# Pair interactions in four chunks of 128 rows in place of three, with another order of TensorE's steps

## The diff under test

The pairs take four chunks of 128 rows (`CHUNKS`), so `SHORT` goes from 12 to 16 columns that are copied straight, and `LONG` from 14 to 10 columns that go through `stage`. A tile is moved by 3 transfers in place of 8; ScalarE issues 1 of the last tile's in place of 3. Rows of `folded` are left that nothing writes, so GpSimd clears it with one memset ahead of its first gather, and the first two spreads wait for it. `w_folded` grows by a quarter. In `ORDER` most grams move up, three quarters of a2 stand ahead of t17, and b2 and c2 ahead of a3.

```diff
--- before.py
+++ after.py
@@ -67,15 +67,14 @@
 RUN = TILE // STRIPS
 GROUP_TILES = TILE // GROUP
 GRAM_BUFS = 4
-CHUNKS = 3
+CHUNKS = 4
 QS = 4
 SHORT = QS * CHUNKS
 LONG = NJ - SHORT
 
 
 
-PARTS = [(1, 6, 26, 0, 3, 24, 0), (2, 9, 16, 0, 3, 21, 0), (2, 25, 7, 0, 3, 21, 16), (0, 3, 20, 0, 3, 18, 0),
-         (3, 12, 20, 0, 3, 15, 0), (0, 23, 9, 0, 2, 13, 0), (0, 23, 4, 2, 1, 13, 9), (0, 27, 5, 2, 1, 14, 9)]
+PARTS = [(2, 12, 20, 0, 2, 17, 0), (0, 4, 26, 0, 4, 23, 0), (1, 8, 24, 0, 4, 19, 0)]
 H1, H2 = 512, 256
 M1, M2 = H1 // 128, H2 // 128
 
@@ -106,14 +105,14 @@
 
 
 ORDER = """
-t0 t1 t2 g0 t3 t4 g1 t5 g2 g3 t6 t7 g4 g5 t8 g6 g7 t9 t10 a0/0 a0/1 g8 t11 a0/2 a0/3 g9 t12 b0
-a1/0 t13 a1/1 a1/2 g10 c0 t14 a1/3 g11 t15 b1 g12 c1 t16 g13 g14 t17 a2/0 g15 a2/1 a2/2 a2/3 d3 b2
-a3/0 a3/1 a3/2 a3/3 c2
+t0 t1 t2 g0 t3 t4 g1 t5 g2 g3 t6 t7 g4 g5 t8 g6 g7 t9 a0/0 a0/1 t10 g8 a0/2 a0/3 t11 g9 b0 t12
+g10 c0 a1/0 a1/1 t13 g11 a1/2 a1/3 t14 g12 b1 t15 g13 c1 t16 g14 a2/0 a2/1 a2/2 t17 a2/3 g15 b2
+c2 d3 a3/0 a3/1 a3/2 a3/3
 """
 STEPS = {"d": "dense", "t": "turn", "g": "gram", "a": "layer1", "b": "layer2", "c": "layer3"}
 
 SCHEDULE = [(STEPS[x[0]], *map(int, x[1:].split("/")), 0)[:3] for x in ORDER.split()]
-ACT_PARTS = 3
+ACT_PARTS = 1
 EARLY_TURNS = (5, 6)
 WD_AFTER = 9
 
@@ -192,6 +191,7 @@
         spread = [sem("spread_v"), sem("spread_a")]
         s_fold = [sem(f"s_fold{t}") for t in range(TILES)]
         s_fold_act = sem("s_fold_act")
+        folded_clear = sem("folded_clear")
         wd_ready = sem("wd_ready")
         l1_ready = sem("l1_ready")
         h1_placed = sem("h1_placed")
@@ -248,6 +248,7 @@
 
         @block.gpsimd
         def _(pool):
+            pool.memset(folded[:], 0.0).then_inc(folded_clear, 1)
             pool.wait_ge(idx_ready, 1)
             for m in range(GATHERS):
                 pool.indirect_dma_start(out=rows[:, m, :], out_offset=None, in_=store[:, :],
@@ -266,6 +267,8 @@
 
             eng.wait_ge(gram_ready, v + 1)
             t = v // GROUP_TILES
+            if v < 2:
+                eng.wait_ge(folded_clear, 1)
             if t >= 2:
                 eng.wait_ge(s_fold[t - 2], 16 * len(PARTS))
             e = int(g0 > 0) if v == GROUPS - 1 else v % 2
```

## The computation

```python
combined = jnp.concatenate([dense_features[:, None, :], sparse_features], axis=1)   # (512, 27, 128)
interactions = jnp.einsum('bnd,bmd->bnm', combined, combined)
interactions_flat = interactions[:, _TRIU_I, _TRIU_J]                               # 351 pairs
z = jnp.concatenate([dense_features, interactions_flat], axis=1)
h = jnp.concatenate([z, r_dense_features], axis=1)
h = jnp.maximum(h @ W_top1 + b_top1, 0.0)       # 607 x 512
h = jnp.maximum(h @ W_top2 + b_top2, 0.0)       # 512 x 256
y = h @ W_top3                                  # 256 x 1
```

## The kernel as it stood

| | |
|---|---|
| time, median of 3 runs | 120.89 us (120.68 to 121.87) |
| profiled execution: time, span | 122.03 us, 120.2 us |
| PE busy | 88.4 us (74%) |
| PEld busy | 74.7 us (62%) |
| VectorE (DVE) busy | 65.9 us (55%) |
| ScalarE (ACT) busy | 66.2 us (55%) |
| GpSimd (POOL) busy | 74.1 us (62%) |
| chain that ended last | POOL 60%, issue 19%, PE 9%, DMA 5% |

### Profiler output for the unedited kernel

The page is one execution under the profiler, slowest core; times in us unless marked ns, Lnnn a source line. Parts: engine busy times, 40 slices in busy tenths (PEclk is TensorE's granted clock), DMA queues, the critical chain, the costliest instruction groups (busy, mean ns, idle before and its releaser), DMA issues.

```text
span 120.2 us, 3454 instructions
## 1 busy us (share of the span) xinstructions
PE 88.4 (74%) x1432; PEld 74.7 (62%) x1432; DVE 65.9 (55%) x181; ACT 66.2 (55%) x145; POOL 74.1 (62%) x76
## 2 busy tenths in 40 slices
PE   0009999999999979386434996849528972999992
PEld 0007888666888857264333985848419761998980
DVE  0078879888988549944970302990310279370322
ACT  5069799999999656792009917003099300463111
POOL 0777878777877776777767777776777760000000
PEclk9999999999999999985555589999995897559999
DMA  2999999999999421233212322221212311011000
GB/s 63 235 232 254 247 285 248 241 238 232 256 274 398 162 71 44 72 78 71 66 44 67 83 68 56 49 64 45 64 50 69 94 46 27 0 29 30 0 0 1
DMA packets 6869, 13.98 MB, mean 116 GB/s; under 512 B 2353, under 2 KB 3037, under 8 KB 6854
## 3 DMA queue, kind: packets, MB, share of 16 engines
q1 hardware_dynamic: 4465, 8.97, 28.9%
q0 software_dynamic: 2304, 4.72, 15.5%
q10 hardware_dynamic: 85, 0.08, 0.3%
HBM read 13.16 MB, written 0.00 MB: 109 GB/s over the span
## 4 chain that ended last, share of the span: by engine, by line
POOL 60%; issue 19%; PE 9%; DMA 5%; ACT 2%; ACTq 1%; POOLq 1%; DVE 1%
POOL rows L253 60%; DMA rows<-store,idx_sb 3%; PE ps_gram L466 2%; PE ps_mlp L489 2%; DMA idx_parts<-idx 2%; PE ps_turn L563 1%; ACTq L213 1%; PE ps_mlp L466 1%; ACT folded L292 1%; POOLq L123 1%; PE ps_gram L456 1%; ACT stage L292 1%; PE ps_mlp L570 1%; PE ps_mlp L496 0%; PE ps_mlp L462 0%
## 5 line engine op out<-in xcount | busy, mean ns | idle before, releaser
L253 POOL DMA_INDIRECT rows<-store,idx_sb x72 | 73.9, 1026 | 24.5 <-issue 21.7
L511 PE MATMUL ps_mlp<-hot,hi 125*128 125x512 f32 x64 | 18.0, 427 | 9.3 <-ACT hi L292 8.8
L439 PE MATMUL ps_turn<-ident,rows 128*128 128x128 f32 x72 | 13.4, 314 | 14.5 <-DMA rows<-store,idx_sb 14.5
L372 DVE TENSOR_SCALAR hot<-bid,row_sb 125x512 fp32r<-125x512 int32 x48 | 19.8, 480 | 3.2 <-DMA bid<-lookup_ids 2.9
L292 ACT ACTIVATE fields_t<-ps_turn 128x64 f32<-128x64 f32 (+7 forms) x16 | 10.8, 783 | 19.5 <-PE ps_turn L439 19.4
L511 PEld LDWEIGHTS ps_mlp<-hot,hi 125*128 125x128 f32 x64 | 12.5, 205 | 13.1 <-ACT hi L292 8.8
L456 PE MATMUL ps_gram<-fields_t 128*27 128x26 f32 x1024 | 15.8, 200 | 5.6 <-DVE fields_t L262 3.5
L439 PEld LDWEIGHTS ps_turn<-ident,rows 128*128 128x128 f32 x72 | 9.0, 156 | 16.9 <-issue 13.7
L456 PEld LDWEIGHTS ps_gram<-fields_t 128*27 128x27 f32 x1024 | 12.9, 113 | 9.3 <-DVE fields_t L262 3.6
L515 PE MATMUL ps_mlp<-hot,lo 125*128 125x512 f32 x64 | 15.9, 390 | 0.0
L262 DVE COPY fields_t<-ps_turn 128x512 f32<-128x512 f32 (+7 forms) x16 | 10.5, 728 | 9.0 <-PE ps_turn L439 9.0
(11 more groups left out here) (32 smaller groups left out, 60.9 us busy)
## 6 DMA issues: line engine op xcount, KB each, us to landing
tab<-tbl SPq DMA_DIRECT2D x8, 448.0 KB
bid<-lookup_ids SPq DMA_DIRECT2D x8, 256.0 KB, 6.7
rows<-store,idx_sb POOLq DMA_INDIRECT x72, 7.1
w_folded_sb<-w_folded SPq DMA_DIRECT2D x1, 768.0 KB, 10.3
w_sb<-w SPq DMA_DIRECT2D x1, 512.0 KB, 9.4
tab<-tbl SPq DMA_DIRECT2D x8, 52.0 KB
dense_sb<-dense_t SPq DMA_DIRECT2D x1, 256.0 KB, 10.7
wd<-w_dense_a SPq DMA_DIRECT2D x1, 256.0 KB, 7.6
```

What stands on the lines that cost most here:

```text
L253: pool.indirect_dma_start(out=rows[:, m, :], out_offset=None, in_=store[:, :], in_offset=bass.IndirectOffsetOnAxis(ap=idx_sb[:, m:m + 1], ...
L372: nc.vector.tensor_scalar(hot[:, k % 2, c, :], bid[0:VP, k % LOADS, :], row_sb[:, c:c + 1], None, ALU.is_equal).then_inc(hot_v, 1)
L439: last = nc.tensor.transpose(ps_turn[:, n % 2, i:i + BLOCKS, :], rows[:, m, :], ident[:])
L511: nc.tensor.matmul(ps_mlp[:, k % 2, :], hi[:, k % 2, c, :], hot[:, k % 2, c, :], start=(c == 0), stop=False)
```

## Timing with the edit

New time over old: 1.0858, so slower.

The changed kernel took 131.53 us (median of 4 runs, 131.22 to 132.85) against 121.38 us for the kernel before beside it: a ratio of 1.0858, interval 1.0754 to 1.0963. It is 8.6% slower. The medians in this document are over all executions of a kernel, while the ratios leave out the slow ones, such as the profiled one of before. The profiled execution of the changed kernel took 131.54 us, with a span of 129.7 us; that of before took 122.03 us, with a span of 120.2.

The account below looks back on a forecast made before the run. It took the kernel's end to be bound first by the gathers, then by one chain. Last-tile layer 1 starting 1.9 us earlier, less 0.9 for passes, plus 0.5, gave about 1.5 us gained: 119.4 us, range 118.1 to 122.0.

Parts of the forecast that it names:

- the start of the sum: Tile 2's three quarters of layer 1 run 99.3 to near 102.8 us; last turn near 103.3, last grams near 105.1.
- What bounds the kernel: End of the kernel: bound first by the gathers, the last landing at 101.7 us with TensorE idle 2.28, then by one chain.
- strongest way to slower: Clock already halved when the three quarters run: they take 7 us, turn slips to 106.5, kernel about 123; no separate chance.
- 1.5 for end and chunks together: Whole change: 1.9 us from an earlier last-tile layer 1, less 0.9 for passes, plus 0.5, about 1.5 us gained.
- Two terms of the sum: Last turn near 103.3 and grams near 105.1 us; last tile's layer 1 starts 1.9 us earlier, last transfer landing near 110.2.
- Layer 1 of the last tile: Last tile: starts 1.9 us earlier, then eight passes more take back 0.9 us.
- The memset: Start, on GpSimd: 2048 numbers fit its first 2.83 idle us; twice the estimated length delays gathers 1.3 us, kernel about 121.
- the copies: VectorE's and ScalarE's copies go at about 1 ns an element.

## Looking back

### Why the prediction was wrong

- **The main cause.** The change makes several of the later grams follow directly on the turn whose copy they need, and moves g13 ahead of t16. The engines take their work in the order in which it is written, so VectorE spread g13 for 5 us before it copied t16; TensorE stood idle 5.61 us for that copy, and its clock fell to 0.50 behind the gap. With g13 alone put behind t16 again the kernel took 123.89 us in place of 131.53. With the rest of the order between t9 and g13 put back as well, it took 120.46 us. With that one step (g13 ahead of t16) moved in the kernel of before and nothing else, that kernel took 4.2% longer (125.8 us). The Trainium skill, "TensorE: Matmul & The Clock Gate", section "Architectural detail: the array is 16× 32×32, not 1× 128×128", says of ScalarE and VectorE that they are strict first in, first out; the trace agrees: the copy of a bank that was turned at 102.2 us started at 106.63, behind the spread and one short copy of 0.28 us.
- **The step that failed** is the start of the sum: that the three quarters of a2 start "from 99.3" and "the last grams end near 105.1, as before". I took g14's start over from the old trace and followed the new order on TensorE alone. But the same list orders VectorE's and ScalarE's work. With g13 ahead of c1 and t16, VectorE's list read spread, copy, where it had read copy, spread. g14 started at 107.86 us, and the last turn, forecast to be done near 103.3, began at 114.03.
- **What bounds the kernel** I named rightly for the kernel before (the gathers, then a chain), and wrongly took to hold after. TensorE waited 14.5 us for gathers before and 1.4 us after. These waits were slack that the old order, with other work between a turn and its gram, kept; the new one spent it on waits for copies, 22.9 us ahead of grams against 4.9. My strongest way to slower, a halved clock from 99 us on (about 123 us), did show a halved clock, but as the aftermath of a gap I hadn't seen; it was worth 2.0 us, for from g14 to the last turn the changed kernel took 6.2 us, and 4.2 with g13 put back behind t16.
- **The end of the order**, with three quarters of a2 ahead of the last turn and b2 and c2 ahead of a3, helped, but less than I forecast. The four chunks with the whole order of before took 122.42 us (1.56% slower than before), and 120.46 with the new end (ratio 1.0006): 1.8 us less, but no gain over the kernel of before, where I had forecast 1.5 for end and chunks together. Two terms of the sum were off even there. With g14 where the old order has it, the three quarters took from 99.92 to 103.74 us, with the clock at 0.71 from 99 to 102 us, so that the last turn was done at 104.3 in place of the forecast 103.3 and the last grams at 106.3 in place of 105.1. And I let layer 1 of the last tile start when its transfers land, near 110.2. It started at 111.10 and waited for no transfer: layer 3 of tile 2 and the last tile's dense part (0.60 and 1.16 us) stand ahead of it, and layer 3 waited 1.27 us for a step of VectorE that stood behind the spread of the last grams. That is the main mistake again, in small. Layer 1 of the last tile took 3.74 us, 0.9 more than before, as forecast. With three chunks and the new end the kernel took 119.88 us, 0.75% less than before: the gain there was lay in the end of the order, not in the chunks.
- **The memset** was no cost: 2048 numbers took 1.80 us and ended at 2.54, and the first gather started at 3.28 us in both kernels. Nor were the copies: the ones to `stage` fell from 384 to 318 ns for 64 elements less, those to `folded` rose from 203 to 220 ns.

### What to carry to other kernels

When one list orders the work of several engines, read a moved step on each of them, and ask first which copy now stands behind which longer job in the same queue; the durations on the engine that is named in the change are the smaller part. A step that needs another engine's answer wants other work between question and answer: waits for the input that vanish from a profile while the time grows mean that this slack was spent. Judge the parts of a change apart, for here the new end of the order was worth 1.8 us with four chunks and 0.9 with three, and one moved step cost 7 us or more in the changed kernel and 5 alone.

### What the runs showed of the hardware

A gap costs more than its length. TensorE's idle 5.6 us were followed by 6.2 us for work that takes 4.2 at full clock, while without the gap the granted clock was 1.00 throughout. In the kernel before, waits of 1.4 to 1.6 us for gathers between 75 and 86 us left the granted clock at 1.00 from 75 to 90 us; one of 2.66 us, up to 90.5, was followed by 0.50 from 92 to 94 us, and the one of 2.28 us by 0.50 as well. The length of one wait alone doesn't tell it: in the changed kernel two short ones, of 1.28 us up to 93.7 and of 0.67 us up to 95.2, were followed by 0.50 from 96 to 98 us. That the profile puts a wait for a copy down as "issue" was new to me too: the longest wait of the changed kernel ahead of a gram bears no engine's name.
